# All tiles of the expert products from split values, first-item splits on VectorE ahead of the second statistics

## The edit

It does five things. `speak_whole` is gone: all 17 tiles are made from split values. VectorE's four `part` calls of the first item move from behind the first multiplications to ahead of them, three before `statistics(1)` and one behind it; the split of the second half of `Wd` moves ahead too. The W1 products are issued so that the two row halves (weights and values on partitions 0 to 63, then 64 to 127) alternate, where before all of one half came first. The second item's W1 products get four banks of their own order (0 to 3), and are made after tile (0, 3). ScalarE's, TensorE's and VectorE's lists are put in another order around this: `add_bias(0)`, `base(0)`, `judge(1)`, the splits of the second item and its expert choice.

```diff
--- before.py
+++ after.py
@@ -877,7 +877,6 @@
     NORMED = (TILES, TILES + 1)
     ITEM_Q = OWN_Q // 2
     NE = 3
-    WHOLE_TILES = 3
     GATE = 10
     def sem(name):
         return ctx.enter_context(nc.semaphore("b_" + name))
@@ -894,9 +893,9 @@
     pTurn = [bank[2], bank[3], bank[7][:, 320:384]]
     pTurned = [bank[2], bank[3], bank[7][:, 384:386]]
     pFirst = bank[5]
-    pO = [bank[3], bank[3], bank[7][:, 416:480]]
-
-    pH = lambda i, h: (bank[0:2] if h == 0 else bank[4:6]) if i == 0 else (bank[0:2] if h == 0 else (bank[2], bank[0]))
+    pO = [bank[2], bank[3], bank[7][:, 416:480]]
+
+    pH = lambda i, h: bank[0:2] if h == 0 else bank[4:6] if i == 0 else bank[2:4]
     pG = (bank[2], bank[1], pEndG)
     pE = (bank[6], bank[4], bank[5])
     pL = bank[7][:, 0:(TILES + 1) * EX].rearrange("p (t e) -> p t e", t=TILES + 1)
@@ -1014,7 +1013,9 @@
 
     def nth_part(i, h, par):
 
-        return 2 * (1 - par) + h + 1 if i == 0 else END_PART + 2 * h + par + 1
+        return 2 * par + h + 1 if i == 0 else END_PART + 2 * par + h + 1
+
+    HEIGHTS = {(0, 1): 1, (0, 0): 2, (1, 0): 3, (1, 1): 4}
 
     def item_quads(i):
         return slice(ITEM_Q * (1 - i), ITEM_Q * (2 - i))
@@ -1121,26 +1122,41 @@
                                            xn[i][0:P, n * b:n * b + n, :].rearrange("p r f -> p (r f)"), g.ident[0:P, 0:P])
             last.then_inc(turned_out, 1)
 
-        def hide_first(par):
-
-            r = slice(F * par, F * par + F)
-            if par == 0:
-                pe.wait_ge(u_high, 1)
+        def hide(i):
+
+            low, high = (0, F), (F, 2 * F)
+            done = 4 * i
+            pe.wait_ge(u_high, i + 1)
+            if i == 0:
                 pe.wait_ge(freed_back, 3)
+            else:
+                pe.wait_ge(activated, 4)
             for h in range(2):
+                if (i, h) == (1, 1):
+                    pe.wait_ge(based, 1)
+                    pe.wait_ge(logits_kept, 1)
                 for weight in range(2):
-                    nc.tensor.matmul(pH(0, h)[par][:], g.W1P[weight][r, 128 * h:128 * h + 128], u[0][0][r, :],
-                                     start=(weight == 0), stop=False)
-            pe.wait_ge(u_made, 1)
+                    for par, (a, b) in enumerate((low, high)):
+                        nc.tensor.matmul(pH(i, h)[par][:], g.W1P[weight][a:b, 128 * h:128 * h + 128], u[i][0][a:b, :],
+                                         start=(weight == 0), stop=False)
+                if i == 1 and h == 0:
+                    low_halves(i, h)
             for h in range(2):
-                nc.tensor.matmul(pH(0, h)[par][:], g.W1P[0][r, 128 * h:128 * h + 128], u[0][1][r, :],
+                if i == 0 or h == 1:
+                    low_halves(i, h)
+
+        def low_halves(i, h):
+
+            pe.wait_ge(u_made, i + 1)
+            for par, (a, b) in enumerate(((0, F), (F, 2 * F))):
+                nc.tensor.matmul(pH(i, h)[par][:], g.W1P[0][a:b, 128 * h:128 * h + 128], u[i][1][a:b, :],
                                  start=False, stop=True).then_inc(hidden, 1)
 
         def judge(i):
 
             pe.wait_ge(activated, 4 * (i + 1))
             if i == 1:
-                pe.wait_ge(heightened, 2)
+                pe.wait_ge(heightened, HEIGHTS[0, 1])
             for par in range(2):
                 for h in range(2):
                     j = ROWS_G * (2 * par + h)
@@ -1154,21 +1170,6 @@
                 last = nc.tensor.matmul(pEndG[ROWS_G * h:ROWS_G * h + ROWS_G], g.Wg[:, h, :], whole_end[:, h, 0, :], start=True, stop=True,
                                         skip_group_check=True)
             last.then_inc(weighed, 1)
-
-        def hide(h, par):
-
-            r = slice(F * par, F * par + F)
-            if (h, par) == (0, 0):
-                pe.wait_ge(u_made, 2)
-                pe.wait_ge(activated, 4)
-            if (h, par) == (1, 0):
-                pe.wait_ge(logits_kept, 1)
-            if (h, par) == (1, 1):
-                pe.wait_ge(heightened, 1)
-            for value, weight in PARTS:
-                last = nc.tensor.matmul(pH(1, h)[par][:], g.W1P[weight][r, 128 * h:128 * h + 128], u[1][value][r, :],
-                                        start=((value, weight) == PARTS[0]), stop=((value, weight) == PARTS[-1]))
-            last.then_inc(hidden, 1)
 
         def hide_end():
 
@@ -1201,25 +1202,20 @@
             pe.wait_ge(gate_kept, min(i, 1) + 1)
             if i == 0:
                 pe.wait_ge(g.bias_here, 16)
-                pe.wait_ge(u_made, 2)
+                pe.wait_ge(logits_kept, 1)
             if i == 1:
-                pe.wait_ge(based, 1)
+                pe.wait_ge(heightened, HEIGHTS[1, 1])
             nc.tensor.matmul(pO[i][0:P, 0:n], gT[k, 0:P], g.bias[k].rearrange("k b c -> k (b c)")[:, 0:n],
                              start=True, stop=True, skip_group_check=True).then_inc(biased, 1)
 
-        def speak_whole(t):
-            if t == 0:
-                pe.wait_ge(gelued, 7)
-            for h in range(2):
-                pe.wait_ge(activated, 2 * (t % 2) + h + 1)
-                last = nc.tensor.matmul(pE[t % NE][:], whole[:, h, t % 2, 128 * (t // 2):128 * (t // 2) + 128], g.Wd[:, h, :],
-                                        start=(h == 0), stop=(h == 1))
-            last.then_inc(spoke, 1)
-
         def speak(i, t):
             n = tile(i, t)
-            pe.wait_ge(chosen, n - NE + 1)
-            if (i, t) == (0, WHOLE_TILES):
+            if n >= NE:
+                pe.wait_ge(chosen, n - NE + 1)
+            else:
+                pe.wait_ge(gelued, 7)
+                pe.wait_ge(activated, 4)
+            if n == 0:
                 pe.wait_ge(g.wd_low, 2)
             pe.wait_ge(parted, END_PART if is_end(i) else nth_part(i, 1, t % 2))
             P = rows(i)
@@ -1250,39 +1246,33 @@
         bring_h(1)
         turn_in(1, FWD)
         turn_out(0)
-        hide_first(0)
-        hide_first(1)
+        hide(0)
         leave(BWD, 1)
         judge(0)
         leave_end()
         turn_in(1, BWD)
         turn_logits(0)
         turn_in_end()
-        speak_whole(0)
-        speak_whole(1)
-        turn_gate(0)
-        turn_out(1)
-        turn_out(2)
-        speak_whole(2)
-        hide_end()
-        hide(0, 0)
-        hide(0, 1)
-        hide(1, 0)
-        for i, t in TILE_ORDER[WHOLE_TILES:]:
+        for i, t in TILE_ORDER:
+            speak(i, t)
+            if (i, t) == (0, 2):
+                turn_gate(0)
+                add_bias(0)
+                turn_out(1)
+                turn_out(2)
+            if (i, t) == (0, 3):
+                hide(1)
+                hide_end()
             if (i, t) == (0, 4):
-                add_bias(0)
-                hide(1, 1)
+                judge(1)
+                judge_end()
             if (i, t) == (0, 5):
-                judge_end()
-                judge(1)
-            if (i, t) == (0, 6):
                 turn_logits(1)
-            if (i, t) == (1, 0):
+            if (i, t) == (0, 7):
                 turn_gate(1)
-            if (i, t) == (1, 2):
+            if (i, t) == (1, 1):
                 add_bias(1)
                 add_bias(2)
-            speak(i, t)
 
     def scalar(act):
         def gelu(d, i):
@@ -1303,14 +1293,13 @@
 
         def activate_whole(h, par):
 
-            act.wait_ge(hidden, 2 * par + h + 1)
+            act.wait_ge(hidden, 2 * h + par + 1)
             nc.scalar.activation(whole[:, h, par, :], pH(0, h)[par][:], ACT.Gelu, bias=g.b1[:, h:h + 1]).then_inc(activated, 1)
 
         def activate_second(h, par):
 
-            act.wait_ge(hidden, 6 + 2 * h + par + 1)
+            act.wait_ge(hidden, 4 + 2 * h + par + 1)
             act.wait_ge(weighed, 1)
-            act.wait_ge(spoke, WHOLE_TILES)
             act.wait_ge(parted, nth_part(0, h, par))
             nc.scalar.activation(whole[:, h, par, :], pH(1, h)[par][:], ACT.Gelu, bias=g.b1[:, h:h + 1]).then_inc(activated, 1)
 
@@ -1320,19 +1309,19 @@
 
         def activate_end(h):
 
-            act.wait_ge(hidden, 4 + 2)
+            act.wait_ge(hidden, 8 + 2)
             nc.scalar.activation(hid[2][0][:, h, 0, :], pEndH[:, h, :], ACT.Gelu, bias=g.b1[:, h:h + 1])
             nc.scalar.activation(whole_end[:, h, 0, :], pEndH[:, h, :], ACT.Gelu, bias=g.b1[:, h:h + 1]).then_inc(end_activated, 1)
 
         def keep_logits(i):
-            act.wait_ge(weighed, 1 + 2 * i)
+            act.wait_ge(weighed, i + 1)
             if i == 1:
                 act.wait_ge(judged, 1)
             nc.scalar.copy(logits[:], pG[i][:]).then_inc(logits_kept, 1)
 
         def keep_logits_end():
 
-            act.wait_ge(weighed, 2)
+            act.wait_ge(weighed, 3)
             nc.scalar.copy(logits_end[:], pEndG[0:2 * ROWS_G]).then_inc(logits_kept, 1)
 
         def tanh(i):
@@ -1406,17 +1395,17 @@
         keep_gate(0)
         high_u(1)
         high_u(2)
+        activate_second(0, 0)
+        activate_second(0, 1)
```

(36 more changed lines are left out.)

## What the kernel has to compute

```python
h = h + attn(layernorm(h))           # two directional state-space scans, exact GELU of each
H = gelu(layernorm(h) @ W1 + b1)     # 64 -> 256, exact GELU
probs = softmax(H @ Wg + bg)         # 8 experts
assign = argmax(probs)
out = sum_e where(assign == e, probs[e] * (H @ Wd[e] + bd[e]), 0)
h = h + out
```

## Where the time went without the edit

| | before |
|---|---|
| time, median of 3 runs | 124.5 us (124.39 to 125.75) |
| the profiled execution: its own time / span of its slowest core (core 6) | 123.72 us / 121.9 us |
| spans of the eight cores | 119.1 to 121.9 us |
| TensorE busy | 104.6 us (86%) |
| VectorE busy | 93.5 us (77%) |
| ScalarE / GpSimd busy | 57.9 us (47%) / 53.4 us (44%) |
| chain that ended last, by engine | PE 46%, DVE 27%, ACT 7%, DMA 7%, POOL 6% |
| core 6, 80 to 86 us: PE busy, granted clock | 5.93 of 6 us, 0.53 |
| core 6, 86 to 92 us: PE busy, granted clock | 6.00 of 6 us, 0.61 |
| core 6, 110 to 116 us: PE busy, granted clock | 6.00 of 6 us, 1.00 |
| core 0, 80 to 84 us: PE busy, granted clock | 2.97 of 4 us, 1.00 |

### One profiled run, no edit

The page is one execution under the profiler, slowest core; times in us unless marked ns, Lnnn a source line. Parts: engine busy times, 40 slices in busy tenths (PEclk is TensorE's granted clock), DMA queues, the critical chain, the costliest instruction groups (busy, mean ns, idle before and its releaser), DMA issues.

```text
span 121.9 us, 1799 instructions; the slowest of 8 cores (119.1 to 121.9 us)
## 1 busy us (share of the span) xinstructions
PE 104.6 (86%) x523; PEld 74.5 (61%) x523; DVE 93.5 (77%) x260; ACT 57.9 (47%) x211; POOL 53.4 (44%) x110
## 2 busy tenths in 40 slices
PE   4979999999799989939996899499999964999930
PEld 2321997989699869716874554138655833577610
DVE  1689799999999785999585438899335699949882
ACT  4623998959789867875134832022807200000000
POOL 2669899898983800000070005405000705435880
PEclk9999999999999999997699999965569999999999
DMA  2699986000000000000000000000000010010011
GB/s 30 73 258 397 323 183 216 12 0 0 0 0 5 0 0 0 3 0 0 0 0 8 0 0 0 0 0 0 0 0 0 0 43 0 0 48 0 0 46 43
DMA packets 2832, 5.14 MB, mean 42 GB/s; under 512 B 318, under 2 KB 1214, under 8 KB 2822
## 3 DMA queue, kind: packets, MB, share of 16 engines
q1 hardware_dynamic: 2822, 5.03, 14.9%
HBM read 4.50 MB, written 0.52 MB: 41 GB/s over the span
## 4 chain that ended last, share of the span: by engine, by line
PE 46%; DVE 27%; ACT 7%; DMA 7%; POOL 6%; issue 4%; SPq 1%; DVEq 0%
PE bank L1229 16%; PE bank L453 10%; DMA a_img<-in_image 7%; DVE a_prod L367 4%; DVE b_hid L1588 3%; PE bank L1169 3%; ACT a_sq L592 2%; ACT b_whole L1307 2%; DVE b_half L1654 2%; PE bank L1207 2%; PE bank L1147 2%; POOL b_guess L1752 2%; POOL b_guess L1744 1%; ACT a_sq L587 1%; PE bank L1088 1%
## 5 line engine op out<-in xcount | busy, mean ns | idle before, releaser
L1229 PE MATMUL bank<-WdP,b_hid 128*128 128x512 f32 (+1 forms) x84 | 22.4, 420 | 1.3 <-DVE b_hid L1588 1.3
L1229 PEld LDWEIGHTS bank<-WdP,b_hid 128*128 128x128 f32 (+1 forms) x84 | 15.5, 190 | 7.9 <-issue 3.1
L1643 DVE TENSOR_TENSOR b_ms<-bank,b_gate 128x512 f32<-128x512 f32 (+1 forms) x17 | 11.7, 688 | 9.6 <-PE bank L1229 9.2
L367 DVE TENSOR_TENSOR a_prod<-bank,a_odd 128x512 f32<-128x512 f32 x24 | 15.3, 678 | 0.0
L1032 POOL TENSOR_TENSOR b_quarter<-b_half 128x256 f32<-128x256 f32 (+1 forms) x8 | 6.0, 749 | 14.7 <-DVE b_half L1654 14.5
L422 PE MATMUL bank<-a_idle 128*128 128x512 f32 (+1 forms) x14 | 8.2, 727 | 1.6 <-DVE a_y L297 1.6
L1036 POOL TENSOR_TENSOR b_res<-b_eighth,b_hs 128x128 f32<-128x128 f32 (+1 forms) x8 | 4.3, 537 | 10.8 <-DVE b_hs L1660 10.3
L1742 POOL TENSOR_SCALAR b_var<-b_mv 128x8 f32<-128x8 f32 x1 | 0.2, 237 | 18.4 <-DVE b_mv L1549 18.4
L367 DVE TENSOR_TENSOR a_prod<-bank,a_even 128x512 f32<-128x512 f32 x12 | 8.2, 681 | 0.1
L1654 DVE TENSOR_TENSOR b_half<-b_ms 128x256 f32<-128x256 f32 (+1 forms) x17 | 8.1, 483 | 0.0
L453 PE MATMUL bank<-a_earlier,a_prod 128*128 128x128 f32 x48 | 7.6, 294 | 0.2 <-DVE a_prod L367 0.2
(11 more groups left out here) (298 smaller groups left out, 251.8 us busy)
## 6 DMA issues: line engine op xcount, KB each, us to landing
a_odd<-in_odd SPq DMA_DIRECT2D x4, 264.0 KB, 9.2
a_img<-in_image SPq DMA_DIRECT2D x2, 512.0 KB, 8.0
a_even<-in_even SPq DMA_DIRECT2D x4, 256.0 KB, 9.3
ffn<-in_ffn SPq DMA_DIRECT2D x1, 672.0 KB, 8.3
tokens<-b_res SPq DMA_DIRECT2D x4, 128.0 KB
a_ssm<-in_ssm SPq DMA_DIRECT2D x1, 256.0 KB, 6.9
bias<-in_bias SPq DMA_DIRECT2D x1, 144.0 KB
small<-in_small SPq DMA_DIRECT2D x1, 82.0 KB, 2.6
```

The lines of the kernel that those rows point to most:

```text
L367: vec.tensor_tensor(prod[:, k], wdyn[:, k].unsqueeze(1).broadcast_to([128, CHANNELS, PAIRS]), there, ALU.mult).then_inc(filtered, 1)
L1229: last = nc.tensor.matmul(pE[n % NE][0:P], hid[i][value][:, h, t % 2, 128 * (t // 2):128 * (t // 2) + P], WdP[weight][:, h, :], start=(k = ...
L1643: vec.tensor_tensor(ms[n % 2][0:P].rearrange("p (e f) -> p e f", e=EX), pE[n % NE][0:P].rearrange("p (e f) -> p e f", e=EX), gate[i][0:P, ...
```

## Forecast, written ahead of the run

From 73 us on the kernel was taken as bound by TensorE. The terms 1.2 + 1.2 + 2.4 - 1.0 = 3.8 us off 124.5 gave 120.7 us, range 118.2 to 124.0.

## Measured

The edit saved 6.7% of the run time.

| | before | after |
|---|---|---|
| time, median | 124.44 us (124.19 to 125.75) | 117.96 us (116.66 to 118.03) |
| ratio to before, 95% interval | | 0.9333 (0.9217 to 0.9450) |
| profiled execution / span of its slowest core | 123.72 / 121.9 us (core 6) | 118.02 / 116.2 us (core 5) |
| TensorE / VectorE busy | 104.6 / 93.5 us | 98.9 / 93.2 us |

What follows compares the result with a forecast made beforehand.

Steps and rivals of the forecast that it cites:

- I count 1.0 us of new waits, at the fourth split and around the turned gate: TensorE, first block: the fourth split delays the first gate by about 1.1 us; 1.0 us of new waits was subtracted.
- The clock was put into the range: Clock adds spread: core 6 with 0.942 takes 2.8 us more than core 5 with 0.983; no term in the sum.
- nothing to absorb the half clock: Hole in front of the second item: once closed, it no longer absorbs a half-clock stretch; counted as spread.
- The second block: Hole in front of the second item: earlier expert choice and ready splits give back 2.4 of 2.9 us.
- Split tiles: First three tiles on TensorE: a whole-value tile took 1.85 us against 1.44, so three split tiles save 1.2 us.
- Paired W1 products: Second item's twelve W1 products: alternating row halves makes them run in pairs and gives back about 1.2 us.
- VectorE's idle time before the second statistics: VectorE, first item's splits: three, at about 1.1 us per call, fit exactly into its 3.62 us of idle time.
- the first item's W1 products gained nothing: First item's W1 products: the gain from alternating row halves is hidden by GELU, so none was counted.
- the rival: TensorE gap near 75 to 80 us brings longer half clock on split products: about 126 us; slower by over 1%: 0.07.

## Afterwards

### Why the prediction was wrong

**The main cause.** The change took waits for VectorE out of TensorE's list, and with them the half clock that followed. From the first W1 product to TensorE's last end (the stretch) a core needed 48.6 to 50.9 us before and 42.95 us after, all eight alike. Putting VectorE's four splits of the first item behind the second statistics in the changed kernel, and nothing else, made this 46.8 to 47.9 us and the kernel 122.42 us, 0.9911 of before. Putting only the second item's splits back in their old places made it 45.5 to 46.9 us and the kernel 119.62 us. Putting only the third tile back behind the gate made it 44.0 us, and 45.5 us on two cores. No run put the whole first block (everything up to the start of tile (0, 4)) back as it was, so its share below rests on the two profiles and on these runs of parts of it.

The forecast was 120.7 us (118.2 to 124.0), the result 117.96 us. The direction was right; the gain was 6.5 us by the medians and 8.3 us by the ratio of 0.9333, for a forecast 3.8. On core 5 of both profiles the stretch is 6.6 us shorter, and it splits up thus:

| part of it | forecast | measured on core 5 |
|---|---|---|
| whole tiles 5.68 to 4.69 us | 1.2 | 1.0 |
| second item's W1 products 2.56 to 1.51 us | 1.2 | 1.05 |
| waits of the first block, 1.41 + 1.03 to 0.71 + 0.35 us | -1.0 | 1.4 |
| waits of the second block, 2.92 to 1.53 us | 2.4 | 1.4 |
| half clock on the two tiles behind that wait, 4.41 to 3.06 us | none | 1.35 |
| small rest of the first block, not assigned | none | 0.5 |

Core 5 kept its clock in the first block. Core 6, the slowest of before, did not: the stretch was 7.8 us longer there than after, 6.5 us of it in the first block (25.04 to 18.56 us) and 1.3 us in the second (25.72 to 24.41 us).

**The step that failed most: "I count 1.0 us of new waits, at the fourth split and around the turned gate".** The new waits were there, 0.71 and 0.35 us, and well sized. But the sum booked only them and left out the old ones that they replaced: 1.41 us for the second item's normed values and 1.03 us for its low halves. The term was a gain of 1.4 us, not a cost of 1.0. The first of them had nothing to cover it, because the third tile and the bias products stood behind it in TensorE's list; before the second, VectorE made two of the first item's splits. With the third tile put back behind the gate a wait of 0.89 us came back; what the bias products cover was not tried alone. A table of TensorE's waits in the same 10 us of before would have shown all of it.

**The clock was put into the range, not into the sum.** The prediction read that one core had a lower mean clock than another, and took it as spread. It was a cost of the holes that the change closes: every core before spent 3 to 10 us of the stretch at 1.2 GHz, none did after. With the second item's splits back, all eight cores fell again behind the hole. The half clock hit cores unequally, and the slowest core, core 6, was one of the two that spent most at it, 10 us. The prediction worried that closing the hole would leave nothing to absorb the half clock. Absorbing did happen before (on core 6 the wait of 1.03 us vanished in the slower products ahead of it), but with the holes shortened there was no half clock left to absorb.

**The second block was oversized and for another reason.** The hole of 2.9 us was said to give back 2.4 us because the choice is made a few tiles earlier. TensorE's order there is unchanged; what changed is that VectorE makes two splits of the second item ahead of the multiplication of tile (0, 5) instead of between it and the choice. It gave back 1.4 us net of a new 0.24 us wait ahead of the second item's gate products; the run that undid only this measured 1.2 us of idle time and 1.4 us of clock.

**Split tiles: the size was near, the worth was not.** Three split tiles are 1.0 us shorter than three whole ones on TensorE. With whole ones put back in the changed kernel the stretch stayed 42.97 us: they need no split, so the 0.71 us wait goes as the 0.7 us of work comes.

**Paired W1 products: size right (1.05 for 1.2 us), cause wrong.** The same products issued three by three on each row half took the same 1.51 us. The time had gone elsewhere: before, the last three of them waited for ScalarE's high value of the second item, which had waited for VectorE's splits of the first (0.96 us on the weight load), and then ran singly, in 0.89 us. With only those splits moved ahead in the kernel before, the three ran beside the bias products and the part around them took 2.77 us instead of 3.75. So most of this term, too, was a wait for VectorE. No run took the pairs away.

**What held:** VectorE's idle time before the second statistics took three splits (3.62 us of idle time became 0.42 us); the first item's W1 products gained nothing (the gate products start 3.94 us behind the first of them before and 3.95 after); and the rival, a longer half clock behind the gap near 75 to 80 us, did not come: TensorE's clock stayed full in the stretch on all eight cores.

**What a move alone brings.** The kernel before with only the first item's splits moved ahead took 125.57 us, 1.0004 (0.9938 to 1.0069) of before: one wait of TensorE went, and the gate, now 1.1 us later, opened another. On cores whose clock fell as before, the stretch was 1.0 to 1.3 us shorter, by the three W1 products. But four cores instead of three fell in the first block, one of them for about 14 us, and no time was gained.

### What to carry to other kernels

When a bottleneck engine has waits in a stretch, list all of them for before, and ask of each whether the change keeps it, before counting new ones; a new wait often stands in an old one's place. Look at the weight loads as well as the products: a wait can stand there alone. Small work of a helper engine belongs into that engine's idle time ahead of the chain that others wait for; how much that pays hangs on whether the bottleneck engine has independent work to cover what it then waits for. Read the granted clock behind each hole, on every core: here 1.2 us of waiting brought another 1.4 us of clock with it, and before the change the three longest cores were the three on which the half clock lasted longest.

### What the runs showed of the hardware

**Half clock behind holes.** TensorE's holes in the expert stage, and on how many cores the clock fell in them or up to 2.5 us behind:

| idle time of TensorE | kernel | cores that fell |
|---|---|---|
| 3.37 us | changed, first item's splits behind the statistics | 8 of 8 |
| 1.15 + 1.32 us, one short product between | changed, second item's splits in the old places | 8 of 8 |
| 1.60 + 1.32 us, the same | before | 5 of 8 |
| 1.60 + 1.32 us, the same | before, first item's splits ahead | 7 of 8 |
| 1.19 + 1.16 us, the same | before, first item's splits ahead | 4 of 8 |
| 1.41 us, then 1.03 us | before | 3 of 8 |
| 0.89 + 0.35 us | changed, third tile behind the gate | 2 of 8 |
| 0.26 us, then 1.03 us | five kernels with the new order there | 0 of 40 |

The four cores that kept their clock behind the 1.60 + 1.32 us had all spent time at half clock earlier in the stage. The Trainium skill, "TensorE: Matmul & The Clock Gate", section "What's actually happening", says that the throttled clock is the default and that activity releases it. These runs agree in part: 0.50 was granted behind the holes and 1.00 in the changed kernel's busy windows, but being busy did not bring the full clock back at once. Core 6 of before ran at 0.53 from 80 to 86 us and at 0.61 from 86 to 92 us with TensorE busy 5.93 and 6.00 of 6 us.

**Products of different row halves start out of the list's order.** Before, the program issued four high products of rows 0 to 63 (L1132), then two low ones of the same rows (L1136), then four high ones of rows 64 to 127 (L1132). Core 5 of before:

```profile
64.47 1.23 PE L1132 MATMUL bank<-b_u,W1P 64*128 64x512 f32 x5 [0.68 <-ACT b_u L1302]
65.51 0.39 PE L1136 MATMUL bank<-b_u,W1P 64*128 64x512 f32 x1
65.55 0.39 PE L1132 MATMUL bank<-b_u,W1P 64*128 64x512 f32 x1
```

Five L1132 started ahead of the first L1136: the fifth is of the other row half and stands behind both L1136 in the list. With 3 + 3 + 3 + 3 products all twelve ran in the time of six (1.51 us, 0.25 us a pair). The Trainium skill, the same page, section "The mechanism" of its part on packing small matmuls, says that products on different row groups overlap, which the trace shows, and that products start strictly in the program's order, which it does not: here the measurement decides, for two row halves.
